# Last feed-forward of an eight-stage kernel: variance by a squaring pass on ScalarE, clips left out, a later tile's first product placed between a tile's turning and its second product, steps written out

**Profile.** How to read it: one execution, slowest core, us unless ns; L and a number is a source line. 1 busy time by engine, 2 the same in 40 slices (tenths; PEclk the granted TensorE clock), 3 DMA queues, 4 the chain that set the end, 5 groups by cost and what they waited for, 6 DMA issues and landing times.

```text
span 4198.9 us, 41456 instructions
## 1 busy us (share of the span) xinstructions
PE 3734.7 (89%) x12733; PEld 1940.3 (46%) x12786; DVE 3069.5 (73%) x4986; ACT 1683.8 (40%) x2649; POOL 669.8 (16%) x647
## 2 busy tenths in 40 slices
PE   5988888989999998999984999899999999998656
PEld 3555655644444444444432444454554554553222
DVE  6787778768889788888898554575574673774887
ACT  4767676632333322433331011254352452551322
POOL 1433333433333110333210000000000000000000
PEclk8999999999999999999996999899999999999887
DMA  3323232424242322444432000221121110110000
GB/s 106 118 91 114 91 115 85 170 109 151 89 154 85 137 81 91 157 154 153 160 113 88 1 0 0 81 71 53 36 71 36 54 64 25 63 56 33 10 10 20
DMA packets 92131, 346.25 MB, mean 82 GB/s; under 512 B 12160, under 2 KB 20480, under 8 KB 78496
## 3 DMA queue, kind: packets, MB, share of 16 engines
q1 hardware_dynamic: 61888, 226.90, 15.1%
q0 software_dynamic: 30048, 116.94, 8.0%
HBM read 281.40 MB, written 62.39 MB: 82 GB/s over the span
## 4 chain that ended last, share of the span: by engine, by line
PE 55%; DVE 25%; issue 10%; ACT 6%; DMA 3%; POOL 0%; DVEq 0%; ACTq 0%; SPq 0%; POOLq 0%
PE ps L994 36%; PE ps L1339 5%; PE ps L1068 4%; PE ps L1329 3%; PE ps L1216 2%; DVE room L1491 2%; PE ps L1164 2%; DVE room L1495 2%; PE ps L1061 1%; DVE room L1499 1%; DMA room<-bc_scratch 1%; DVE stat L1453 1%; DVE room L1504 1%; DVE stat L1955 1%; DVE room L1960 1%
## 5 line engine op out<-in xcount | busy, mean ns | idle before, releaser
L994 PE MATMUL ps<-room 128*128 128x512 bf16 (+1 forms) x2873 | 955.7, 490 | 99.3 <-ACT room L942 49.0
L994 PE MATMUL ps<-lnT,room 128*128 128x512 f32 x2240 | 990.5, 598 | 22.6 <-DVE room L1685 8.1
L590 POOL TENSOR_TENSOR idle<-idle 128x1 f32<-128x1 f32 x288 | 477.8, 1659 | 1502.2 <-ACT room L795 553.3
L994 PEld LDWEIGHTS ps<-lnT,room 128*128 128x128 f32 x2240 | 427.2, 192 | 570.3 <-issue 534.7
L994 PEld LDWEIGHTS ps<-room 128*128 128x128 bf16 (+1 forms) x2912 | 401.2, 141 | 623.8 <-issue 329.0
L1164 PE MATMUL ps<-room 128*128 128x512 f32 x864 | 379.0, 596 | 8.5 <-DVE room L1637 8.5
L669 ACT ACTIVATE room<-room,small 128x511 f32<-128x511 f32 x256 | 163.6, 709 | 367.1 <-DVE room L1495 354.8
L994 PE MATMUL ps<-down_rows,room 128*128 128x256 f32 x1024 | 250.2, 400 | 47.5 <-ACT room L789 45.2
L1552 DVE TENSOR_TENSOR_SCAN room<-room 128x2048 f32<-128x2048 f32 x64 | 283.2, 4424 | 6.2
L1495 DVE TENSOR_TENSOR_SCAN room<-room 128x2048 f32<-128x2048 f32 x64 | 283.4, 4428 | 5.4
L1919 DVE TENSOR_REDUCE stat<-ps 128x1 f32<-128x512 f32 x256 | 177.1, 692 | 131.8 <-PE ps L994 131.8
(11 more groups left out here) (217 smaller groups left out, 4912.3 us busy)
## 6 DMA issues: line engine op xcount, KB each, us to landing
kv_stash<-room POOLq DMA_DIRECT2D x128, 256.0 KB, 2.7
room<-in_ffn SPq DMA_DIRECT2D x16, 2048.0 KB, 10.9
room<-bc_scratch POOLq DMA_DIRECT2D x128, 256.0 KB, 3.6
room<-kv_stash SPq DMA_DIRECT2D x64, 512.0 KB, 3.5
room<-stash POOLq DMA_DIRECT2D x24, 1024.0 KB, 9.5
room<-in_ffn SPq DMA_DIRECT2D x20, 1024.0 KB, 5.0
room<-in_ffn SPq DMA_DIRECT2D x12, 1536.0 KB, 7.9
room<-bc_scratch SPq DMA_DIRECT2D x64, 256.0 KB, 3.7
```

The costliest lines, as they stand in the source:

```text
L590: nc.gpsimd.tensor_tensor(idle[:, :], idle[:, :], idle[:, :], ALU.add).then_inc(zeros_added, 1)
L994: last = nc.tensor.matmul(out, lhsT, rhs, start=(i == 0), stop=(i == len(parts) - 1))
```

**Old kernel.**

- time, median of 3 runs: 4199.0 us (4193.92 to 4204.99)
- the profiled execution: 4200.43 us, its span 4198.9 us
- first gelu of the last stage begins (L969, timeline): 3848.90 us
- span 3853 to 4199 us (346 us): busy PE, DVE, ACT: 213.38, 288.68, 99.06 us
- the same stretch, granted clock of TensorE: 0.82 of full
- L1960, L1962: the two normalizing passes on VectorE, mean: 2352, 2351 ns
- L1964: largest magnitude, mean: 2286 ns
- L1976: upper clip on VectorE, x16: 11.1 us, mean 694 ns
- L1958: joining the statistics, x16: 4.1 us, mean 258 ns
- L1981, L1984: the two passes of `final`, mean: 746, 752 ns
- L957, L942, L937: gelu, copy of the turned tile, copy of the turned input, on ScalarE, mean: 1968, 1870, 586 ns
- L969: load of ScalarE's function table, once in the stage: 1.28 us

**Task.**

```python
def activation_quant(x):
    scale = 127.0 / jnp.clip(jnp.max(jnp.abs(x), axis=-1, keepdims=True), EPS, None)
    return jnp.clip(jnp.round(x * scale), -128.0, 127.0) / scale

def bitlinear(x, w, b):                       # weight_quant(w): values -1, 0, 1 over a scale
    return jnp.einsum('bsd,fd->bsf', activation_quant(x), weight_quant(w)) + b

def layernorm(x, gamma, beta):
    mu = jnp.mean(x, axis=-1, keepdims=True)
    var = jnp.var(x, axis=-1, keepdims=True)
    return (x - mu) * jax.lax.rsqrt(var + EPS) * gamma + beta

# last stage: h = layernorm(gelu(bitlinear(_layernorm(x), w1, b1)), gamma, beta)   4 x 512 x 2048
#             x = x + tanh(g_ffn[3]) * bitlinear(h, w2, b2)                        4 x 512 x 512
```

**Patch.** The 128 x 2048 gelu result no longer goes through VectorE's statistics. The gelu instruction sums its rows as it goes; a one-column instruction on ScalarE makes the negative mean; a second full pass on ScalarE squares (value - mean), sums the rows, and writes its result to a scratch tile in bf16 that nothing reads. The upper and lower clips go, as a value scaled by its own row's largest magnitude to 127 doesn't pass 127; the subtraction of 1.5 x 2^23 that went with them becomes a third full pass on ScalarE, which writes bf16. TensorE's order in a step is `transpose_x(u+3)`, `turn_hidden(u)`, `hidden(u+3)`, `out(u)`. VectorE's is `normalize(u)` alone, with `final(u-2)` inside it, ahead of the row maximum; `bit_front` of the next batch comes in each batch's second step, and its scales and bias diagonals have two buffers. The loops over batches are written out for all 16 tiles.

```diff
--- before.py
+++ after.py
@@ -218,13 +218,14 @@
         wo3 = t3(ring[:, 2 * SLOT - H * D:], H)
 
         b_w = room[:, BIT_W:BIT_W + NK * F3].bitcast(BF16)
-        (b_ga0, b_ga1, b_hq, b_hqT, b_tmp) = split(arena[:, 0:H * S], F3, F3, F3 // 2, F3 // 2, D)
-
-        (b_b1, b_gamma, b_beta, b_b2, b_nx, b_xq, b_xqT, b_diag) = split(
+        (b_ga0, b_ga1, b_hq, b_hqT, b_tmp, b_dev, b_diag1) = split(arena[:, 0:H * S], F3, F3, F3 // 2, F3 // 2, D, F3 // 2, NT * P)
+
+        (b_b1, b_gamma, b_beta, b_b2, b_nx, b_xq, b_xqT, b_diag0) = split(
             arena[:, H * S:BIT_W], F3, F3, F3, D, NT * D, NT * D // 2, D // 2, NT * P)
         b_ga = (b_ga0, b_ga1)
+        b_diag3 = (t3(b_diag0, NT), t3(b_diag1, NT))
         b_w1, b_w2 = b_w[:, 0:NK * F3], b_w[:, NK * F3:]
-        b_xq, b_xqT, b_hq, b_hqT = (v.bitcast(BF16) for v in (b_xq, b_xqT, b_hq, b_hqT))
+        b_xq, b_xqT, b_hq, b_hqT, b_dev = (v.bitcast(BF16) for v in (b_xq, b_xqT, b_hq, b_hqT, b_dev))
...
@@ -289,6 +290,7 @@
         b_wloaded, b_wq_ready = [sem("b_wloaded0"), sem("b_wloaded1")], sem("b_wq_ready")
         b_xq_ready, b_xtr, b_xT_ready, b_mm1, b_gelu = (
             sem("b_xq_ready"), sem("b_xtr"), sem("b_xT_ready"), sem("b_mm1"), sem("b_gelu"))
+        b_mean, b_sq = sem("b_mean"), sem("b_sq")
         b_scale_ready, b_round, b_hq_ready, b_htr, b_hT_ready, b_mm2, b_done = (
             sem("b_scale_ready"), sem("b_round"), sem("b_hq_ready"), sem("b_htr"), sem("b_hT_ready"), sem("b_mm2"), sem("b_done"))
 
@@ -337,15 +339,10 @@
 
             return scratch[bass.ds(b * (2 * DS) + (m * (B * 2 * DS) + i), 1), :].partition_broadcast(P)
 
-        def bit_steps(eng, step):
-
-            for j in range(NT):
-                step(0, j, first=(j == 0))
-            with eng.Fori(1, B - 1) as c:
-                for j in range(NT):
-                    step(c, j)
-            for j in range(NT):
-                step(B - 1, j, left=NT - j)
+        def bit_steps(step):
+
+            for u in range(B * NT):
+                step(u, u % NT)
 
         def batch_tiles(b, last):
 
@@ -929,7 +926,8 @@
                 batches(act, body)
 
             def bitnet(stage):
-                dq1, sc2, rnd = stat[:, 116:120], stat[:, 132:134], stat[:, 134:135]
+                dq1s, sc2, rnd, unrnd = (stat[:, 116:120], stat[:, 152:156]), stat[:, 132:134], stat[:, 134:135], stat[:, 135:136]
+                total, mean, squares = stat[:, 48:50], stat[:, 50:52], stat[:, 52:54]
 
                 def take_xqT(u):
                     act.wait_ge(b_xtr, u + 1)
@@ -941,34 +939,51 @@
                     act.wait_ge(b_mm2, u)
                     nc.scalar.activation(b_hqT, psb(5, 2), ACT.Copy).then_inc(b_hT_ready, 1)
 
-                def scale_up(u, j):
+                def gelu(u):
+
+                    i, j = slice(u % 2, u % 2 + 1), u % NT
+                    act.wait_ge(b_mm1, u + 1)
+                    nc.scalar.activation(b_ga[u % 2], ps[:, 0:4, :], ACT.Gelu, scale=dq1s[u // NT % 2][:, j:j + 1],
+                                         accum_out=total[:, i]).then_inc(b_gelu, 1)
+
+                def deviations(u):
+
+                    i = slice(u % 2, u % 2 + 1)
+                    act.wait_ge(b_gelu, u + 1)
+                    nc.scalar.activation(mean[:, i], total[:, i], ACT.Copy, scale=-1.0 / F3).then_inc(b_mean, 1)
+                    act.wait_ge(b_mean, u + 1)
+                    nc.scalar.activation(b_dev, b_ga[u % 2], ACT.Square, bias=mean[:, i], accum_out=squares[:, i]
+                                         ).then_inc(b_sq, 1)
+
+                def quantize(u, j):
 
                     act.wait_ge(b_scale_ready, u + 1)
                     nc.scalar.activation(b_ga[j % 2], b_ga[j % 2], ACT.Identity, scale=sc2[:, j % 2:j % 2 + 1], bias=rnd
                                          ).then_inc(b_round, 1)
-
-                def step(batch, j, first=False, left=B * NT):
-                    u = batch * NT + j
-                    if left > 1:
-                        act.wait_ge(b_mm1, u + 2)
-                        if not first:
-                            act.wait_ge(b_hq_ready, u)
-                        jn = (j + 1) % NT
-                        nc.scalar.activation(b_ga[jn % 2], ps[:, 0:4, :], ACT.Gelu, scale=dq1[:, jn:jn + 1]
-                                             ).then_inc(b_gelu, 1)
-                    if not first:
-                        take_hqT(u - 1)
-                    scale_up(u, j)
-                    if left > 2:
-                        take_xqT(u + 2)
+                    act.wait_ge(b_round, u + 1)
+                    act.wait_ge(b_htr, u)
+                    nc.scalar.activation(b_hq, b_ga[j % 2], ACT.Identity, bias=unrnd).then_inc(b_hq_ready, 1)
+
+                def step(u, j):
+                    quantize(u, j)
+                    if u + 2 < B * NT:
+                        act.wait_ge(b_hq_ready, u + 1)
+                        gelu(u + 2)
+                    if u + 3 < B * NT:
+                        take_xqT(u + 3)
+                    if u + 2 < B * NT:
+                        deviations(u + 2)
+                    take_hqT(u)
 
                 act.wait_ge(x_done, B * stage)
                 take_xqT(0)
                 take_xqT(1)
-                act.wait_ge(b_mm1, 1)
-                nc.scalar.activation(b_ga[0], ps[:, 0:4, :], ACT.Gelu, scale=dq1[:, 0:1]).then_inc(b_gelu, 1)
-                bit_steps(act, step)
-                take_hqT(B * NT - 1)
+                gelu(0)
+                take_xqT(2)
+                deviations(0)
+                gelu(1)
+                deviations(1)
+                bit_steps(step)
 
             plan = [lambda: mamba(0), lambda: ffn(1, 0), lambda: attention1(2), lambda: ffn(3, 1),
                     lambda: gate_mamba(4), lambda: ffn8(5), lambda: attention3(6), lambda: bitnet(7)]
@@ -1365,56 +1380,53 @@
             def bitnet(stage):
                 w1, w2 = t3(b_w1, NK), t3(b_w2, NF)
                 xT, hT = t3(b_xqT, NK), t3(b_hqT, NF)
-                xq3, diag3 = t3(b_xq, NT), t3(b_diag, NT)
-
-                def transpose_x(j):
+                xq3 = t3(b_xq, NT)
+
+                def transpose_x(u):
+                    pe.wait_ge(b_xq_ready, u // NT + 1)
                     for k in range(NK):
-                        mm = nc.tensor.transpose(psb(4)[:, k * P:(k + 1) * P], xq3[:, j, k * P:(k + 1) * P], identb_)
+                        mm = nc.tensor.transpose(psb(4)[:, k * P:(k + 1) * P], xq3[:, u % NT, k * P:(k + 1) * P], identb_)
                     mm.then_inc(b_xtr, 1)
 
-                def hidden(u, j):
+                def hidden(u):
 
                     pe.wait_ge(b_xT_ready, u + 1)
+                    pe.wait_ge(b_gelu, u)
                     for f in range(4):
                         cols = slice(f * 512, (f + 1) * 512)
                         mm = product(ps[:, f, :], [(xT[:, k, :], w1[:, k, cols]) for k in range(NK)]
-                                     + [(diag3[:, j, :], b_b1[:, cols])])
+                                     + [(b_diag3[u // NT % 2][:, u % NT, :], b_b1[:, cols])])
                     mm.then_inc(b_mm1, 1)
 
-                def out(u):
+                def turn_hidden(u):
 
                     pe.wait_ge(b_hq_ready, u + 1)
                     for f in range(NF):
                         mm = nc.tensor.transpose(psb(5, 2)[:, f * P:(f + 1) * P], b_hq[:, f * P:(f + 1) * P], identb_)
                     mm.then_inc(b_htr, 1)
+
+                def out(u):
+
                     pe.wait_ge(b_hT_ready, u + 1)
                     pe.wait_ge(b_done, u)
                     product(ps[:, 7, :], [(hT[:, f, :], w2[:, f, :]) for f in range(NF)]).then_inc(b_mm2, 1)
 
-                def step(batch, j, first=False, left=B * NT):
-                    u = batch * NT + j
-                    if not first:
-                        out(u - 1)
-                    if left > 2:
-                        jn = (j + 2) % NT
-                        if jn == 0:
-                            pe.wait_ge(b_xq_ready, batch + 2)
-                        transpose_x(jn)
-                        pe.wait_ge(b_gelu, u + 2)
-                        hidden(u + 2, jn)
+                def step(u, j):
+                    if u + 3 < B * NT:
+                        transpose_x(u + 3)
+                    turn_hidden(u)
+                    if u + 3 < B * NT:
+                        hidden(u + 3)
+                    out(u)
 
                 pe.wait_ge(x_done, B * stage)
-                pe.wait_ge(b_xq_ready, 1)
                 pe.wait_ge(b_b1_loaded, 16)
-                for u in range(2):
+                for u in range(3):
                     if u:
-                        pe.wait_ge(b_xT_ready, 1)
+                        pe.wait_ge(b_xT_ready, u)
                     transpose_x(u)
-                    if u:
-                        pe.wait_ge(b_gelu, 1)
-                    hidden(u, u)
-                bit_steps(pe, step)
```

(104 more changed lines are left out.)

**Predicted.** VectorE set the last stage's pace before; after, all three engines lie between 10.8 and 11.9 us a tile, taken as 12.5 us. Sum: 3854 + 16 x 12.5 + 36 + 18 = 4108 us; predicted 4110 us, range 4092 to 4132 us.

**Effect.** Faster: a run takes 2.3% less time than it did.

The changed kernel takes 4104.9 us, median of 4 runs (4101.4 to 4109.2), beside 4201.7 us for the kernel before on the same chip: ratio 0.9773, 95% interval 0.9754 to 0.9792, 97 us less. The prediction was 4110 us.

A forecast was written before the change was run, and what follows sets the result against it.

The forecast's parts named there:

- That leaves 11.6 us a tile: VectorE in the last stage: 6.9 us of work and waiting go from each tile, leaving 11.6 us, and 12.2 us a front.
- All three engines wait for the others a little: 12.5 us a tile: Last stage: VectorE, ScalarE and TensorE each need 10.8 to 11.9 us a tile; with small mutual waits, 12.5 us.
- The 11.9 us that the forecast gave TensorE: TensorE for each tile: first product 6.9 us, second 3.5 us, turning 1.5 us, 11.9 us in all.
- Fronts still stall the rest, 3 x 12 us: Last stage: the three fronts of next batches still hold up the other work, adding 3 x 12 us, 36 in the sum.
- The first tile starts some 3 us later: Start of the last stage: the squaring pass delays the first tile some 3 us, to about 3854 us.
- After the last scale about 18 us: End of the kernel: two ScalarE passes, turning, copy, second product, final passes and store take about 18 us.
- The next first product put into the gap keeps TensorE at its fast rate in most of it: TensorE's second product, slow after a 3.2 us wait for the copy, runs mostly fast with the next first product between.
- slow rate: TensorE's second product before the change was taken to run at the slow rate after a 3.2 us wait.
- The price of the two full passes added to ScalarE, 2.09 us each: ScalarE gains two full passes a tile at 2.09 us each, for 10.8 us a tile in all.
- The strongest way to the other side: TensorE's clock stays low throughout: 23.8 us a tile, end about 4250 us; no chance of its own, slower overall 0.02.

**Why the prediction was right.**

The time, 4104.9 us against 4110 us forecast, and the mechanism held; three terms of the sum were off and partly cancelled, two of them too low (the fronts and the first tile's start) and one too high (the tile). That the number came within 5 us is in part luck. A front is VectorE's work on the input of a whole batch of four tiles, done once for each further batch (`bit_front`).

**The main cause.** VectorE set the pace of the last stage before, at 18.5 us a tile, and sets it after, at 11.5 us. What went from it for each tile is the statistics, the subtraction with both clips, and the 2.2 us it stood waiting for ScalarE's rounding pass ahead of them. With all of it put back and everything else of the change kept, a tile took 18.4 us again and the kernel 4189.0 us beside 4197.3 us for the kernel before. The statistics alone were worth 31.0 us of the stage, the subtraction and clips alone 54.3 us. From its first instruction on a gelu result to its last scale, VectorE took 327.1 us before (3851.0 to 4178.1 us) and 224.5 us after (3856.7 to 4081.1 us), 102.6 us less. Counted up, 16 tiles of 7.0 us less are 112 us, less the 4.1 us of the last tile's wait and clips, which stood behind the last scale, and less 3 x 1.3 us by which tiles with a front gained less: 104 us. The later start of the first tile takes 13.2 us of the measured 102.6 us, and the end behind the last scale became 2.1 us shorter (20.8 to 18.7 us): 91.5 us, and the stage became 91.6 us shorter.

**"That leaves 11.6 us a tile" for VectorE:** right; 11.48 us.

**"All three engines wait for the others a little: 12.5 us a tile":** mis-sized; 11.5 us, 16 us in all. In the steady stretches the other two engines hide behind VectorE completely: turning, both products and the transposes fill 11.5 us on TensorE at the full clock, and ScalarE stands 0.8 us in a tile and works 10.7 us. The 11.9 us that the forecast gave TensorE counted each piece apart, while the pieces overlap at their ends: without a wait TensorE repeats at 11.46 us, 0.02 us below VectorE. There is no margin behind this, as the run with the order of the two products undone shows.

**"Fronts still stall the rest, 3 x 12 us":** mis-sized; 14.2 us each, 43 us. In the kernel before a front added 12.9 us to a tile, but in these tiles ScalarE's rounding pass finished while the front ran, and VectorE's usual wait of 2.2 us for it didn't occur. The front itself was 15.1 us (4072.99 to 4088.06 us in the trace of before), and less the 0.7 us of its upper clip, which the change drops, that is 14.4 us, near the 14.2 us. The forecast subtracted the clip from 12.9 us and left the hidden wait out.

**"The first tile starts some 3 us later":** the step that failed most. From the first gelu to VectorE's first instruction it became 15.3 us, where it had been 2.1 us: 13 us more. ScalarE's program has the copy of the third tile's turned input between the first gelu and the first squaring pass, and TensorE makes that input only behind the second tile's first product, so ScalarE stood 10.3 us. With these two put in the other order alone the kernel took 4093.3 us, and the stage became 10.6 us shorter: the changed kernel leaves this much of its gain unused. The first gelu itself came 7.5 us earlier than in the profile before, which hid the miss in the sum: the forecast had VectorE begin at 3854 us, and it began at 3856.7 us.

**"After the last scale about 18 us":** right; 4081.1 to 4099.8 us is 18.7 us.

With the measured terms the sum is 3856.7 + 16 x 11.48 - 3 (the first two tiles have no final passes inside) + 43 + 18.7 = 4099 us, the profiled span.

**"The next first product put into the gap keeps TensorE at its fast rate in most of it":** right in kind. The granted clock over the stage rose from 0.82 to 0.90, and was 1.00 in a steady stretch. Before, the second product followed a wait of 3.2 us, and in the tile at 3962.84 us the middle of its weight loads (3963.68 to 3966.67 us) came 0.427 us apart, its last ones faster; the granted clock over that product was 0.66. So the forecast's "slow rate" was only a part of it, and in 3 of the 16 tiles the second product took 3.4 to 3.6 us, fast from the start, behind much the same wait. After, it follows the first product directly and both run in 10.29 us. The Trainium skill, "TensorE: Matmul & The Clock Gate", section "Wait — 56ns, not 53.3ns?", gives 426.7 ns and 215.7 ns from start to start for 512 columns at 1.2 and 2.4 GHz. The trace agrees: 0.427 us is the low level, and of the 10.29 us after, 32 bf16 products at the high one would be 6.9 us by an estimate from that page, which leaves 0.42 us for each of the eight f32 instructions that the trace has for the bias in a tile. But the order is not the main cause: with the order of the two products and of ScalarE's copy undone and VectorE light the kernel took 4137.4 us, 33 us more in the stage, and with VectorE's work back all the rest of the change, the new order included, brought 8 us. It is what lets TensorE keep up, not what set the pace.

**The price of the two full passes added to ScalarE, 2.09 us each:** right, a little high; 2.00 us. Each sum over a row adds an instruction of 0.19 us, of which some 0.1 us stands behind the end of the pass. The Trainium skill, "ScalarE: Activation LUTs", section "What ACT_TABLE_LOAD costs", puts a pass with a bias from a tensor at about 1990 ns for 2048 columns, whatever the function. The trace agrees: 2002 ns for the square, and after the one load of its function table, 1.28 us ahead of the first gelu, ScalarE ran gelu, square, identity and copy to the end of the stage without another.

The strongest way to the other side, TensorE at its low level throughout and a tile of 23.8 us, did not come: the granted clock is 1.00 from 3902 to 3925 us and 0.90 over the stage.

**What to carry to other kernels.**

Find the engine whose own instructions follow each other without a gap in the chain of waits, and price a change by what it takes from that engine, waits ahead of the removed instructions included; what the idle engines take on is free until one of them reaches the new pace, and here TensorE came within 0.02 us of a tile of 11.48 us and ScalarE within 0.8 us, so by these numbers less work on VectorE alone would bring next to nothing more in the steady tiles; no run tried it. The cost of a piece of work read from the distance between two tiles can hide a wait that it covered, so add its instructions up as well. When a step is put on another engine's program, read what stands ahead of it in that program at the start of the stage: an order that costs nothing in the steady state delayed the first tile by 10.3 us, and the pacing engine carried that to the end.

**What the runs showed that was not expected.**

The loops over batches cost almost nothing: in the kernel before, statistics of neighbouring tiles start 18.5 us apart where the steps are in a loop (3954.65 to 3973.16 us) and 18.4 us where they are written out (4109.98 to 4128.39 us). With the order of the two products undone, TensorE falls into a rhythm of two tiles, 14.5 and 16.2 us, behind the same wait of 2.86 us each time. A sum over a row asked of a ScalarE pass shows as an instruction of its own, 0.19 us, which begins some 0.1 us before the pass ends (gelu 3841.37 to 3843.34 us, its sum 3843.23 to 3843.42 us).
